# First loads on one queue, and another order of the last turn, in a recommendation tower

### What does this kernel compute?

```python
e = jnp.stack([tbl_0[ids[:, 0]], ..., tbl_25[ids[:, 25]]], axis=1)
combined = jnp.concatenate([dense[:, None, :], e], axis=1)      # 2048 x 27 x 128
inter = jnp.einsum('bfd,bgd->bfg', combined, combined)
z = jnp.concatenate([dense, inter[:, iu, ju]], axis=1)          # iu < ju
h = jnp.concatenate([z, dense], axis=1)                         # 2048 x 607
h = jnp.maximum(h @ W_top1 + b_top1, 0.0)                       # 512
h = jnp.maximum(h @ W_top2 + b_top2, 0.0)                       # 256
y = h @ W_top3                                                  # 1
```

### What does the change do?

At the start, the index list of the gathers comes in two pieces on two semaphores: that of the first half at the head of SyncE's queue, the rest behind table 2. Table 0 moves from ScalarE's queue to SyncE's, between ids 0 and ids 1. In the last turn, TensorE takes both pieces of the first half's second gram block and the third group of transposes before layer unit 0, the last two groups of transposes before unit 2, and unit 2 between the two gram blocks of the last half; ScalarE and VectorE are ordered to fit. In the last layer 2, the products with the high part of `h1` no longer wait for the low part.

```diff
-        idx_in = sem("idx_in")
+        idx_in = [sem(f"idx_in{s}") for s in range(2)]
...
-            sp.dma_start(idx[:, :, :], idx_in_order).then_inc(idx_in, DMA)
-            load_one(0)
-            load_one(1)
-            for k in range(1, NS):
+            sp.dma_start(idx[:, 0:1, :], idx_in_order[:, 0:1, :]).then_inc(idx_in[0], DMA)
+            for k in range(NS):
+                load_one(k)
                 load_table(k)
-                if k + 1 < NS:
-                    load_one(k + 1)
+                if k == 2:
+                    sp.dma_start(idx[:, 1:HALVES, :], idx_in_order[:, 1:HALVES, :]).then_inc(idx_in[1], DMA)
                 if k == 7:
                     load_x(0)
...
-            gp.wait_ge(idx_in, DMA)
             for h in range(HALVES):
+                if h < 2:
+                    gp.wait_ge(idx_in[h], DMA)
                 for g in range(groups(h)):
...
                 if i >= 2:
                     result(i - 2)
+                copy_turned(2 * i + 1, 2)
                 if i == LAST:
                     layer1(i - 1, 0)
-                copy_turned(2 * i + 1, 2)
-                if i == LAST:
                     layer1(i - 1, 1)
-                    layer1(i - 1, 2)
                     copy_turned(2 * i + 1, 3)
                     copy_turned(2 * i + 1, 4)
+                    layer1(i - 1, 2)
...
-            src = selected_tables[0].rearrange("(p c) d -> p (c d)", c=VC[0])
-            act.dma_start(stage(0)[0:112, :], src[0:112, :]).then_inc(stage_in[0], DMA)
-            act.dma_start(stage(0)[112:VP, :], src[112:VP, :]).then_inc(stage_in[0], DMA)
...
+            copy_gram(2 * LAST, 1)
+            split_x_last()
             split_h1(LAST - 1, 0)
-            copy_gram(2 * LAST, 1)
             split_h1(LAST - 1, 1)
-            split_x_last()
+            copy_gram(2 * LAST + 1, 0)
             split_h1(LAST - 1, 2)
-            copy_gram(2 * LAST + 1, 0)
             copy_gram(2 * LAST + 1, 1)
             split_h1(LAST - 1, 3)
...
                 else:
+                    grams(2 * i, 1, 0)
+                    grams(2 * i, 1, 1)
+                    turn_rows(2 * i + 1, 2)
                     layer1(i - 1, 0)
-                    grams(2 * i, 1, 0)
-                    turn_rows(2 * i + 1, 2)
                     layer1(i - 1, 1)
-                    grams(2 * i, 1, 1)
-                    layer1(i - 1, 2)
                     turn_rows(2 * i + 1, 3)
                     turn_rows(2 * i + 1, 4)
...
                 for c in range(C1):
+                    pe.wait_ge(h1_hi_ready, LAST * C1 + c + 1)
+                    for m in range(C2):
+                        for n, w in enumerate((w2_hi, w2_lo)):
+                            pe.matmul(gram_ps[:, m, 0:COLS], w[:, c, m, :], h1_hi[:, c, :],
+                                      start=(c == 0 and n == 0), stop=False)
                     pe.wait_ge(h1_lo_ready, LAST * C1 + c + 1)
                     for m in range(C2):
-                        for n, (w, h) in enumerate(((w2_hi, h1_hi), (w2_hi, h1_lo), (w2_lo, h1_hi))):
-                            mm = pe.matmul(gram_ps[:, m, 0:COLS], w[:, c, m, :], h[:, c, :],
-                                           start=(c == 0 and n == 0), stop=(c == C1 - 1 and n == 2))
+                        mm = pe.matmul(gram_ps[:, m, 0:COLS], w2_hi[:, c, m, :], h1_lo[:, c, :],
+                                       start=False, stop=(c == C1 - 1))
...
             grams(2 * LAST + 1, 0, 0)
             grams(2 * LAST + 1, 0, 1)
+            layer1(LAST - 1, 2)
             grams(2 * LAST + 1, 1, 0)
             grams(2 * LAST + 1, 1, 1)
             layer1(LAST - 1, 3)
```

### What does the profiler show before the change?

The page is one execution under the profiler, slowest core; times in us unless marked ns, Lnnn a source line. Parts: engine busy times, 40 slices in busy tenths (PEclk is TensorE's granted clock), DMA queues, the critical chain, the costliest instruction groups (busy, mean ns, idle before and its releaser), DMA issues.

```text
span 359.6 us, 14584 instructions
## 1 busy us (share of the span) xinstructions
PE 325.3 (90%) x6336; PEld 304.4 (85%) x6336; DVE 266.3 (74%) x783; ACT 176.4 (49%) x280; POOL 247.9 (69%) x264
## 2 busy tenths in 40 slices
PE   0866799987999999999999999999999999997696
PEld 0856688876999999998999999998999999997585
DVE  3999978995988669867888678876985789712331
ACT  2555546372425645465445653564447453464214
POOL 4777777777777777777777777777777777775000
PEclk9999999996999999999999999999999999998999
DMA  8999533465422833273334632283326532441230
GB/s 192 265 256 243 150 107 120 128 203 157 114 74 95 227 81 98 67 244 104 102 72 160 188 98 71 66 249 95 94 71 209 139 97 67 145 100 48 67 80 0
DMA packets 33741, 46.26 MB, mean 129 GB/s; under 512 B 20300, under 2 KB 23628, under 8 KB 33677
## 3 DMA queue, kind: packets, MB, share of 16 engines
q1 hardware_dynamic: 24420, 27.49, 26.6%
q0 software_dynamic: 8192, 16.79, 17.6%
q10 hardware_dynamic: 1065, 1.04, 0.9%
HBM read 38.21 MB, written 7.09 MB: 126 GB/s over the span
## 4 chain that ended last, share of the span: by engine, by line
PE 70%; DVE 17%; DMA 5%; issue 4%; SPq 2%; ACT 1%; DVEq 0%
PE select_ps L688 34%; DVE onehot L541 12%; PE gram_ps L717 12%; PE mlp_ps L732 8%; PE turn_ps L702 7%; PE mlp_ps L744 4%; PE mlp_ps L734 3%; DVE tab_lo L514 2%; DMA ids_sb<-in_ids_cols 2%; SPq L279 1%; DMA z_dram<-gram_sb 1%; DMA half_dram<-gram_sb 1%; DMA late<-z_dram 1%; PE gram_ps L832 1%; DVE gram_sb L553 1%
## 5 line engine op out<-in xcount | busy, mean ns | idle before, releaser
L366 POOL DMA_INDIRECT rows_sb<-in_tbl,idx x256 | 247.0, 965 | 81.3 <-issue 76.6
L541 DVE TENSOR_SCALAR onehot<-ids_sb,row_ids_f 125x256 fp32r<-125x256 int32 x640 | 199.8, 383 | 19.7 <-DMA ids_sb<-in_ids_cols 13.9
L688 PE MATMUL select_ps<-onehot,tab_hi 125*128 125x256 f32 x640 | 166.7, 297 | 20.7 <-DVE tab_lo L514 10.8
L688 PE MATMUL select_ps<-onehot,tab_lo 125*128 125x256 f32 x640 | 159.8, 286 | 0.0
L688 PEld LDWEIGHTS select_ps<-onehot,tab_hi 125*128 125x128 f32 x640 | 124.5, 194 | 26.5 <-issue 21.4
L688 PEld LDWEIGHTS select_ps<-onehot,tab_lo 125*128 125x128 f32 x640 | 124.8, 195 | 0.0
L404 ACT COPY xt<-turn_ps 128x512 f32<-128x512 f32 (+1 forms) x65 | 79.5, 1227 | 28.8 <-PE turn_ps L702 25.6
L393 ACT COPY xt<-select_ps 128x256 f32<-128x256 f32 x50 | 33.8, 695 | 55.5 <-PE select_ps L688 44.9
L717 PEld LDWEIGHTS gram_ps<-xt 128*27 128x27 f32 x4096 | 43.8, 105 | 19.5 <-issue 10.8
L717 PE MATMUL gram_ps<-xt 128*27 128x27 f32 x4096 | 52.6, 193 | 8.0 <-issue 4.2
L702 PE MATMUL turn_ps<-ident,rows_sb 128*128 128x128 f32 x256 | 40.7, 282 | 0.0
(11 more groups left out here) (81 smaller groups left out, 272.8 us busy)
## 6 DMA issues: line engine op xcount, KB each, us to landing
ids_sb<-in_ids_cols SPq DMA_DIRECT2D x21, 384.0 KB
z_dram<-gram_sb SPq DMA_DIRECT2D x7, 864.0 KB, 4.4
rows_sb<-in_tbl,idx POOLq DMA_INDIRECT x256, 2.5
xt<-in_tbl SPq DMA_DIRECT2D x7, 448.0 KB
late<-z_dram SPq DMA_DIRECT2D x84, 26.0 KB
ids_sb<-in_ids_cols SPq DMA_DIRECT2D x17, 128.0 KB, 7.7
x_sb<-in_dense_t SPq DMA_DIRECT2D x8, 128.0 KB
late<-in_w SPq DMA_DIRECT2D x4, 256.0 KB
```

Of the source, the lines that this page charges most:

```text
L366: gp.indirect_dma_start(out=rows_sb[:, h % 2, f, :], out_offset=None, in_=gathered_tables[f], in_offset=bass.IndirectOffsetOnAxis(ap=idx[: ...
L541: ins = dve.tensor_scalar(onehot[:, (c0 + c) % RING, :], ids_sb[0:VP, n % 2, k % IDS_PART, :], row_ids_f[:, int(k == NS - 1), r:r + 1], No ...
L688: mm = pe.matmul(select_ps[:, s % 2, 0:COLS], tab[:, VAT[k] + r, :], onehot[:, (c0 + c) % RING, :], start=(r == 0 and tab is tab_hi), stop ...
```

### How fast was the old version?

| | |
|---|---|
| median of 3 runs (lowest, highest) | 360.15 us (358.29, 362.73) |
| profiled execution, own time / span | 361.37 us / 359.6 us |
| TensorE, VectorE, GpSimd, ScalarE busy | 90%, 74%, 69%, 49% |
| chain that ended last | TensorE 70%, VectorE 17%, DMA 5%, issue 4% |
| gathers: count, mean of one, median to landing | 256, 965 ns, 2.5 us |
| GpSimd idle before gathers: all, without a visible wait | 81.3 us, 76.6 us |

### What did the forecast say?

TensorE, 90% busy, and GpSimd's 256 gathers were taken to pace the kernel. The last turn's 3.9 to 5.9 us plus the last layer's 0.4 gave 4.3 to 6.3, likeliest 5.0: 355.2 us, range 351.8 to 358.4.

### Faster or slower?

New time over old: 0.9918, so faster.

The kernel after the change takes 358.0 us in the median of 15 runs, that of before 361.58 us in the 15 runs beside them: a ratio of 0.9918, 95% interval 0.9891 to 0.9944, or 2.0 to 3.9 us less. The profiled execution of after took 360.61 us with a span of 358.9 us and is the slowest of its 15, so the two traces are compared by stretches, not by their spans.

What follows compares the result with a forecast made beforehand.

Steps and rivals of the forecast that it cites:

- the wait for z is filled: Last turn: two gram pieces and four transposes put ahead of layer 1 fill its 1.91 us wait for z.
- unit 2 as a cost of 1.4 us: Last half: the unit put between the gram blocks, with three more products, adds 1.4 us to the path.
- the gap as one that may well stay: Last gram block: 1.94 of the 5.9 us is a gap without a visible wait, which may well stay.
- 1.2 us from the start: First turn: gathers some 1.3 us and ids some 2 us earlier, tables 1 and 2 little sooner; counted as 1.2 us.
- a late first split: Start, danger case: table 0 behind ids delays the first split by over a microsecond; with other delays, about 362 us.
- the last gather as what holds the last grams: Last turn: path runs through the last gather; last grams start near 331.1 for 336.47, end about 335.1 for 341.0; 3.9 to 5.9 us.
- The last layer: Last layer, 2.98 us: only two of the final six products still wait for the low half; 0.4 us.

### Why was the prediction right in direction and wrong in size?

**The main cause.** The kernel became 0.8% faster (ratio 0.9918, 0.9891 to 0.9944; median 358.0 us for 361.58) through the new order of the last turn. With that order alone, and the old start, the ratio is 0.9927 (0.9889 to 0.9965); with the new start alone it is 0.9985 (0.9952 to 1.0019). Forecast were 5.0 us (4.3 to 6.3), to 355.2 us in a range of 351.8 to 358.4; 3.0 us of 361.58 came (1 less 0.9918), 2.0 to 3.9 by the interval, less than the least gain forecast. The median lies in the range, near its slow end. It fell short of the forecast because the new start brought nothing that these runs resolve, and because the last grams are held by TensorE's own order and not by the last gather. These steps are judged one by one.

**Right, but worth little here: the wait for z is filled.** The forecast was that gram pieces and transposes fill the 1.91 us that TensorE waited for z. After the change there is no wait for z, but a gap of 1.64 us without a visible wait stands in the pieces that fill it. What came of the new order in the two traces is mostly elsewhere. From the end of its regular work to the end of the last grams, TensorE stood idle for 1.91 (z), 1.63 (evicted rows) and 1.94 us (the gap in the last block) before, 5.48 in all; after the change for 1.64, 1.61 and 0.27 us, 3.52 in all. Layer units 0 to 2 took 5.97 us before and 5.98 after. So 1.67 of the 1.96 us saved come from unit 2, which now runs where the last block had its gap, and 0.27 from the wait for z. The forecast had counted unit 2 as a cost of 1.4 us there, and the gap as one that may well stay. From the copy of y that follows TensorE's regular work to VectorE's last copy of grams it took 15.9 us before and 15.8 with the new start alone; with the new order 13.8 after the change, 15.3 with the last turn alone, 13.9 with table 0 on its old queue, and 14.4 with unit 2 put back to its old place.

**Wrong: 1.2 us from the start.** The ids were to come some 2 us sooner and the index list 1.3, and both came sooner (first one-hot at 5.63 for 6.97, first gather at 2.71 for 5.08). The step that failed is that VectorE's first turn follows the first one-hot. It follows the tables as well. Tables 0, 1 and 2 were split at 7.57, 10.57 and 13.58, in place of 5.74, 9.63 and 12.06; VectorE waited 0.42 and 1.15 us for them, and the first turn's last eviction came at 45.85 for 45.29; in the five traces with the new start it came at 45.40 to 46.05, in the two with the old one at 45.28 and 45.29. The forecast had named a late first split, by over a microsecond, as a danger, and left it out of its sum; it came 1.83 us late. The DMA engines are busy for 0.89 of the first 45 us, at 223 GB/s (before: 0.90 and 221), so a load that is drawn ahead delays another. With table 0 alone put back on its old queue the trade shows from the other side: table 0 at 5.39, but ids at 6.85 and the first gather at 4.45, and a first turn that ends at 45.33. The Trainium skill says (DMA: Bandwidth & Descriptors, "Issuing engines are not separate DMA queues") that transfers from several engines run on the same 16 DMA engines and that a second issuing engine only saves issue time. The end of the first turn agrees with that; the single transfer does not: issued 0.92 us earlier on its own queue, table 0 was there 2.18 us earlier.

**Wrong: the last gather as what holds the last grams.** This step carried 3.9 to 5.9 us of the forecast's sum. It took the last gather (issue, 2.5 us of landing, transpose, eviction) as what the last grams wait for, and put their start at 331.1 (its terms as printed, 328.96 less 1.3 and plus 2.5, give 330.2; the gather's own 0.95 us make the difference). The gathers did better than that in their issue, the last one at 325.49 for 328.96, though the median landing took 3.3 us for 2.5; and the last grams still started at 336.31. A part of that lies ahead: in this trace, the slowest of its 15, y was copied at 327.12 for 325.11. The rest is TensorE's own order, which was left out: units 0 and 1 stand ahead of the last transposes, and ScalarE evicts unit 1 before the rows. The gap of 1.64 us in the gram block stands in that path. The clock fell to 1.2 GHz behind it, so that unit 1 took 2.57 us, where unit 2 took 1.62; before the change unit 0 had paid as much, 2.91 us behind the wait for z. And the wait of 1.61 us for the evicted rows, 1.63 before, stayed. With the last transposes put ahead of unit 1 the wait for evictions was gone, TensorE waited 0.49 us for the last gather, the time from the y copy to the last grams fell from 9.2 to 6.7 us, about 1.5 of it because units 0 and 1 ran at full clock in that trace, and the ratio was 0.9851 (0.9771 to 0.9931). There y was copied at 322.83 and the last gather had landed by 327.83; with unit 1 (1.44 us) still ahead of them, the transposes, by these rows, would have waited for no gather. So the landing of the gathers is the next limit, half a microsecond wide, and was not the one that held the changed kernel. It is close behind: with table 0 on its old queue, and the last gather issued at 330.56, the last transposes did wait 1.43 us for it.

**The gap without a visible wait.** The forecast left open whether the 1.94 us gap in the last block would stay. It belongs to TensorE's instructions, which come too late there. Each such gap follows a packet of the instruction queue: before, one at 338.06 and no matmul from 338.40 to 340.34; after, one at 326.71 and none from 327.43 to 329.07. The stretch from 326.70 to 326.80 of the trace after, by DMA queue (packets, MB, share):

```profile
DMA packets 1, 0.02 MB, mean 164 GB/s; under 512 B 0, under 2 KB 0, under 8 KB 0
...
q8 instruction: 1, 0.02, 58.1%
```

The queue brings 50 packets and 0.82 MB in the run, about 16 KB each; the trace has 12868 instructions of TensorE (6336 matmuls, 6336 weight loads, 196 others), 257 a packet. Counted in the eight traces, there are 17 idle times of 0.25 us or more between two gram matmuls, 0.27 to 2.61 us long. They stand behind 1985, 6849, 11969, 12225 or 12481 of TensorE's instructions and nowhere else, and these numbers lie multiples of 256 apart; in all 17 the next matmul comes 2.2 to 2.9 us after a packet of this queue. Runs of gram matmuls, 64 in about 0.7 us and so 256 instructions in about 1.4, use such a packet up in less than that. Where slower work lies between, nothing is seen of it: with unit 0 and the transposes between the two pieces of the second block both ran without a gap; with unit 2 taken out from between the last two blocks the gap there was 2.59 us, where it had been 0.27. The Trainium skill (Runtime: NRT & Kernel Launch, "Instruction fetch mechanics") has blocks of 16 KiB or 256 instructions, and calls their cost mostly hidden. Size and count agree with the 16 KB and the multiples of 256 measured here; hidden it is in most places, and not in a run of small matmuls.

**The last layer.** Forecast were 0.4 us from products that no longer wait for the low part of `h1`. From the end of unit 0's cast to the last product it took 3.57 us before (352.40 to 355.97) and 3.42 after (351.83 to 355.25), 0.15 us less; the products alone took 2.98 and 2.96. The chain after shows why:

```profile
351.95 0.33 PE mlp_ps L747 x16
352.29 0.67 PE gram_ps L827 x4
```

TensorE first does the result of the turn before (0.33 us) and then its 24 products without a pause: it is bound by itself.

**What stays open.** How the gain divides between the filled wait for z and unit 2 in the gap. The two traces give nearly all of it to unit 2; but with unit 2 put back the gap returned, 2.59 us, and yet the ratio was 0.9915 (0.9873 to 0.9958), the same as after. Units 0 to 2 ran at full clock in that trace, 4.31 us for 5.98, and single traces place the stretch in question to about a microsecond. When the units run at the lower clock is open as well: after the change unit 1 did and unit 0 in part, with the last turn alone unit 0 did, and neither did in the four other traces with a changed last turn.

### What carries over to other kernels?

At a start where the DMA engines are near full, add up the landing of everything that the first stage needs, not of the load that is drawn ahead. Before naming a transfer as what holds a block, write down what its engine must do ahead of it in program order: here two layer units and an eviction lay in front, and the earlier gathers brought nothing. Put slower work between runs of small matmuls, and don't fill a wait with a long run of them: here 1.91 us of wait came back as 1.64 us of gap without a visible cause.

### What did the runs show of the hardware?

That TensorE can run out of instructions was not expected: gaps of 0.27 to 2.61 us in sequences of small gram matmuls, at the same places in the program from run to run, multiples of 256 instructions apart (51 matmuls before the end of the last block in all eight traces). A gap can also cost behind itself: with the new start alone, 2.61 us without a matmul were followed by a layer unit of 2.22 + 0.64 us at a granted clock of 0.50, where unit 2 after the change took 1.26 + 0.36 us at 1.00. Not each does: in the same trace unit 0, behind a wait of 2.33 us for z, took 1.33 + 0.36 us at 1.00. The chain of before has such a gap in the third turn too, 2.31 us at 82.78, as has that of after, 2.58 us at 83.31, both with a granted clock of 0.72 from 80 to 92 us, where the six other traces have no gap there and a clock of 1.00. Their first y is copied at 126.3 to 127.1 us, in place of 128.79 and 129.63: 1.6 to 3.4 us, about as much as the whole change is worth, go with a gap that comes and goes. Why it does is not known.
